# Folding two pairs of weights of the third stage on the chip

## The diff under test

Instead of multiplying by Wq and then by the routers, one product of the two is made once, before the first sequence, and each sequence multiplies by that. The same is done with the leaf values and the output weight. For each sequence the product with Wq and its copy to SBUF go, and so do the two products with the leaf values and their copy. The last product now takes the 256 leaf probabilities in two halves of 128, so it has four products of 128 columns where it had two, and it moves to another place in TensorE's order.

```diff
         def pe(k):
+            def folded():
+                p.matmul(PS[:, 5, 0:GATES], fq[:, :], rt[:, :], start=True, stop=True)
+                for c in range(2):
+                    mm = p.matmul(PS[:, 5, SEQ + c * P:SEQ + (c + 1) * P], lv[:, c, :], wo[:, :], start=True, stop=True)
+                mm.then_inc(folded_mm.sem)
             def tx(s):
-                    p.wait_ge(*r_in.at(s - 1))
+                    p.wait_ge(*lT_in.at(s - 1))
-            def fproj(s):
-                p.wait_ge(*xnT_in.at(s))
-                p.matmul(PS[:, 6, 0:SEQ], fq[:, :], xnT[:, s % 2, :], start=True, stop=True).then_inc(f_mm.sem)
             def gproj(s):
-                p.wait_ge(*f_in.at(s))
+                p.wait_ge(*xnT_in.at(s))
+                if s == 0:
+                    p.wait_ge(*rt_in.at(0))
                 for t in range(TILES):
-                    mm = p.matmul(PS[:, 6, t * SEQ:t * SEQ + GATES], fqT[:, t * P:t * P + P], rt[:, :], start=True, stop=True)
+                    mm = p.matmul(PS[:, 6, t * SEQ:t * SEQ + GATES], xnT[:, s % 2, t * P:t * P + P], rt[:, :], start=True, stop=True)
-            def rproj(s):
-                p.wait_ge(*lT_in.at(s))
-                for c in range(2):
-                    mm = p.matmul(PS[:, 6, 0:SEQ], lv[:, c, :], lpT[:, c, :], start=(c == 0), stop=(c == 1))
-                mm.then_inc(r_mm.sem)
             def weighted(s, u):
-                                  start=(u == 0 and c == 0), stop=False, skip_group_check=True)
+                                  start=(u == 0 and c == 0), stop=(u % 2 == 1 and c == 2 * G - 1), skip_group_check=True)
             def project(s):
-                p.wait_ge(*r_in.at(s))
+                p.wait_ge(*lT_in.at(s))
+                if s == 0:
+                    p.wait_ge(*lv_in.at(0))
                 for t in range(TILES):
-                    mm = p.matmul(PS[:, 7, t * P:(t + 1) * P], rT[:, t * P:t * P + P], wo[:, :], start=False, stop=True, skip_group_check=True)
+                    for c in range(2):
+                        mm = p.matmul(PS[:, 7, t * P:(t + 1) * P], lpT[:, c, t * P:t * P + P], lv[:, c, :], start=False, stop=False, skip_group_check=True)
             if k == NSEQ:
                 weighted(k - 1, 3)
-                project(k - 1)
                 return
+            if k == -1:
+                folded()
             scores(k, 0)
             scores(k, 1)
             weighted(k - 1, 1)
             weighted(k - 1, 2)
             scores(k, 2)
             leaves(k)
             weighted(k - 1, 3)
-            rproj(k)
-            project(k - 1)
             scores(k, 3)
             tx(k + 1)
             turn_p(k, 0)
-            fproj(k + 1)
             queries(k + 1)
             gproj(k + 1)
             turn_p(k, 1)
             weighted(k, 0)
             keys(k + 1)
+            project(k)
             values(k + 1, 0)
             turn_p(k, 2)
...
         def act(k):
-            def fturned(s):
-                a.activation(fqT[:, :], PS[:, 6, 0:SEQ], ACT.Copy).then_inc(f_in.sem)
+            def folded():
+                a.wait_ge(*folded_mm.at(0))
+                a.activation(rt[:, :], PS[:, 5, 0:GATES], ACT.Copy).then_inc(rt_in.sem)
+                a.activation(lv[:, :, :], PS[:, 5, SEQ:2 * SEQ].rearrange("p (c n) -> p c n", c=2), ACT.Copy).then_inc(lv_in.sem)
-            def rturned(s):
-                a.activation(rT[:, :], PS[:, 6, 0:SEQ], ACT.Copy).then_inc(r_in.sem)
+            if k == -1:
+                folded()
             lturned(k)
-            rturned(k)
             xt(k + 1)
             exponent(k, 2)
-            fturned(k + 1)
             ln(k + 2)
```

More of the change, by code:

```diff
@@ L1260, in L2 @@
         yield
-        for to, fr in ((wq[:, :], d["L2_attn_Wq_T"]), (wk[:, :], d["L2_attn_Wk_T"]), (wv[:, :], d["L2_attn_Wv_T"]), (fq[:, :], d["L2_ffn_Wq_T"]),
-                       (rt[:, :], d["L2_ffn_routers_T"]), (lv[:, :, :], d["L2_ffn_leaf_values"].rearrange("(c p) d -> p c d", p=P)),
+        for to, fr in ((wq[:, :], d["L2_attn_Wq_T"]), (wk[:, :], d["L2_attn_Wk_T"]), (wv[:, :], d["L2_attn_Wv_T"]), (fq[:, :], d["L2_ffn_Wq"]),
+                       (rt[:, :], d["L2_ffn_routers_T"]), (lv[:, :, :], d["L2_ffn_leaf_values_T"].rearrange("d (c p) -> d c p", p=P)),
                        (wo[:, :], d["L2_ffn_Wout_w_T"]), (bo[:, :], row(d["L2_ffn_Wout_b"], P))):
@@ L1268, in L2 @@
             "st_in:2", "mv_in:2", "lnv", "rstd", "xn_out:2", "xn_turned", "xnT_in", "x_kept")
-        q_mm, k_mm, v_mm, f_mm, q_in, k_in, v_in, f_in = self.signals("q_mm", "k_mm", "v_mm:2", "f_mm", "q_in", "k_in", "v_in:2", "f_in")
+        q_mm, k_mm, v_mm, q_in, k_in, v_in = self.signals("q_mm", "k_mm", "v_mm:2", "q_in", "k_in", "v_in:2")
+        folded_mm, rt_in, lv_in = self.signals("folded_mm", "rt_in", "lv_in")
         scored, s_max, s_sub, s_exp, s_sum, s_inv, p_turned, pT_in, o_mm = self.signals(
@@ L1273, in L2 @@
         g_mm, g_exp, g_ln, g_right, g_left, level = self.signals("g_mm", "g_exp", "g_ln", "g_right", "g_left", f"level:{DEPTH}")
-        l_turned, lT_in, r_mm, r_in, w_mm, x_done = self.signals("l_turned", "lT_in", "r_mm", "r_in", "w_mm", "x_done")
+        l_turned, lT_in, w_mm, x_done = self.signals("l_turned", "lT_in", "w_mm", "x_done")
         RING = ('S0', 'S1', 'S2', 'S3', 'Q', 'K', 'V0', 'V1')
@@ L1311, in tx, with gproj @@
                 if s:
-                    p.wait_ge(*r_in.at(s - 1))
+                    p.wait_ge(*lT_in.at(s - 1))
                 p.transpose(PS[:, 6, 0:P], xn[:, 0, :], ident[:, :])
                 p.transpose(PS[:, 6, P:SEQ], xn[:, 1, :], ident[:, :]).then_inc(xn_turned.sem)
-            def fproj(s):
+            def gproj(s):
                 if not seq(s):
@@ L1319, in fproj @@
                 p.wait_ge(*xnT_in.at(s))
-                p.matmul(PS[:, 6, 0:SEQ], fq[:, :], xnT[:, s % 2, :], start=True, stop=True).then_inc(f_mm.sem)
-            def gproj(s):
-                if not seq(s):
-                    return
-                p.wait_ge(*f_in.at(s))
+                if s == 0:
+                    p.wait_ge(*rt_in.at(0))
                 for t in range(TILES):
-                    mm = p.matmul(PS[:, 6, t * SEQ:t * SEQ + GATES], fqT[:, t * P:t * P + P], rt[:, :], start=True, stop=True)
+                    mm = p.matmul(PS[:, 6, t * SEQ:t * SEQ + GATES], xnT[:, s % 2, t * P:t * P + P], rt[:, :], start=True, stop=True)
                 mm.then_inc(g_mm.sem)
@@ L1481, in xt @@
                     a.wait_ge(*v_mm.all(s - 2))
-                    a.wait_ge(*f_mm.at(s - 2))
+                    a.wait_ge(*g_mm.at(s - 2))
                 a.activation(xnT[:, s % 2, :], PS[:, 6, 0:SEQ], ACT.Copy).then_inc(xnT_in.sem)
-            def fturned(s):
[L1486 to L1490, removed]
-                a.activation(fqT[:, :], PS[:, 6, 0:SEQ], ACT.Copy).then_inc(f_in.sem)
+            def folded():
+                a.wait_ge(*folded_mm.at(0))
+                a.activation(rt[:, :], PS[:, 5, 0:GATES], ACT.Copy).then_inc(rt_in.sem)
+                a.activation(lv[:, :, :], PS[:, 5, SEQ:2 * SEQ].rearrange("p (c n) -> p c n", c=2), ACT.Copy).then_inc(lv_in.sem)
             def gate_exp(s):
@@ L1517, in lturned @@
                 if s:
-                    a.wait_ge(*r_mm.at(s - 1))
+                    a.wait_ge(*w_mm.at(s - 1))
                 a.activation(lpT[:, :, :], PS[:, 6, :].rearrange("p (c n) -> p c n", c=2), ACT.Copy).then_inc(lT_in.sem)
-            def rturned(s):
[L1522 to L1526, removed]
-                a.activation(rT[:, :], PS[:, 6, 0:SEQ], ACT.Copy).then_inc(r_in.sem)
             def taken(s, to, mm, done, x):
@@ L1759, in L2 @@
         vv = self.sb("vv", [P, 2, TILES, H * P])
-        fqT = self.sb("fqT", [P, SEQ])
         gt = self.sb("gt", [P, TILES, LEAVES])
@@ L1776, in L2 @@
         lpT = self.Z[:, 9:11, 1:]
-        rT = self.Z[:, 15, 1:]
         self.part.x_done = x_done
@@ L3329, in laid_out @@
                                                   (2, ("Wq", "Wk", "Wv"))) for w in ws}
-    how.update(L0_attn_Wp=padded, L1_ffn_b1=cols(4), L2_ffn_Wq=turn, L2_ffn_routers=turn, L2_ffn_Wout_w=turn,
+    how.update(L0_attn_Wp=padded, L1_ffn_b1=cols(4), L2_ffn_routers=turn, L2_ffn_leaf_values=turn, L2_ffn_Wout_w=turn,
                L3_attn_in_proj_w=turn, L3_attn_x_proj_w=cols_t(2), L3_attn_dt_proj_w=turn,
```

## The program it belongs to

```python
# third block, second half: xn is the normalised input
q     = xn @ Wq.T                            # 128 -> 128
gate  = sigmoid(q @ routers.T)               # 255 gates for each token
lp    = leaf_probs(gate)                     # 256 products of gates along the tree's paths
r     = lp @ leaf_values                     # 256 -> 128
ffn   = r @ Wout_w.T + Wout_b
x     = x + attention(xn) + ffn
```

## The kernel as it stood

| quantity | value |
|---|---|
| device time, median of 3 (lowest to highest) | 4618.05 us (4612.4 to 4628.29) |
| time of the profiled execution | 4615.32 us |
| span of the profile | 4614.0 us |
| TensorE (PE) busy | 4353.3 us, 94% |
| VectorE (DVE) busy | 3712.9 us, 80% |
| GpSimd (POOL) busy | 3650.9 us, 79% |
| ScalarE (ACT) busy | 3235.8 us, 70% |
| mean granted TensorE clock | 0.985 of full |

### One profiled run, no edit

How to read it: one execution, slowest core, us unless ns; L and a number is a source line. 1 busy time by engine, 2 the same in 40 slices (tenths; PEclk the granted TensorE clock), 3 DMA queues, 4 the chain that set the end, 5 groups by cost and what they waited for, 6 DMA issues and landing times.

```text
span 4614.0 us, 141541 instructions
## 1 busy us (share of the span) xinstructions
PE 4353.3 (94%) x56640; PEld 2935.0 (64%) x56640; DVE 3712.9 (80%) x5128; ACT 3235.8 (70%) x6002; POOL 3650.9 (79%) x1951
## 2 busy tenths in 40 slices
PE   7889899978887999999999999999999999999998
PEld 4556688854443666666666666666666666666665
DVE  6874466659998788888888888888888888888885
ACT  4666656557775677777777777777777777777775
POOL 2223344459997999989999999999999899999993
PEclk9999999989999999999999999999999999999998
DMA  2000000013331222332323323332233322322222
GB/s 82 2 2 2 2 1 1 1 77 159 156 161 53 61 66 66 73 70 64 70 63 75 74 60 70 74 72 64 61 69 73 73 63 64 80 67 68 61 65 54
DMA packets 164390, 290.70 MB, mean 63 GB/s; under 512 B 44063, under 2 KB 61350, under 8 KB 159654
## 3 DMA queue, kind: packets, MB, share of 16 engines
q1 hardware_dynamic: 162310, 281.40, 23.4%
q10 hardware_dynamic: 1440, 0.24, 0.0%
HBM read 90.16 MB, written 2.62 MB: 20 GB/s over the span
## 4 chain that ended last, share of the span: by engine, by line
PE 56%; DVE 4%; issue 4%; DMA 2%; ACT 1%; POOL 1%; SPq 1%; DVEq 0%; ACTq 0%; POOLq 0%
PE ps L2629 18%; PE ps L2687 8%; PE ps L2699 7%; PE ps L2644 7%; PE ps L2660 5%; PE ps L2673 3%; PE ps L2725 3%; PE ps L2741 3%; PE ps L2732 3%; DMA L3f_vw<-L3f_v 2%; DVE L3f_ss L3024 1%; DVE L3f_raw L3041 1%; PE ps L2706 1%; PE ps L2712 1%; SPq L2475 0%
## 5 line engine op out<-in xcount | busy, mean ns | idle before, releaser
L3224 POOL TENSOR_TENSOR L3f_t<-L3f_raw,L3f_rot 128x1024 f32<-128x1024 f32 x384 | 1085.5, 2827 | 198.9 <-DVE L3f_raw L3041 194.2
L2629 PE MATMUL ps<-L3f_wqkv,all_z 128*128 128x512 f32 x2304 | 1146.9, 604 | 9.9 <-DVE L3f_raw L3041 8.9
L3241 POOL TENSOR_TENSOR L3f_raw<-L3f_raw,L3f_t 128x1024 f32<-128x1024 f32 x384 | 914.8, 2382 | 7.5
L3233 POOL TENSOR_TENSOR L3f_raw<-L3f_raw,L3f_rot 128x1024 f32<-128x1024 f32 x384 | 910.0, 2370 | 7.5
L2840 ACT ACTIVATE L3f_sqr<-ps 128x512 f32<-128x512 f32 x768 | 452.5, 596 | 267.4 <-PE ps L2629 264.4
L3041 DVE TENSOR_TENSOR L3f_raw<-ps,L3f_ri 128x512 f32<-128x512 f32 x768 | 498.6, 686 | 159.9 <-ACT L3f_ri L2850 151.2
L3024 DVE TENSOR_REDUCE L3f_ss<-L3f_sqr 128x8 f32<-128x512 f32 x768 | 515.0, 679 | 105.8 <-ACT L3f_sqr L2840 100.2
L2644 PEld LDWEIGHTS ps<-all_ident,L3f_raw 128*128 128x128 f32 x3072 | 362.8, 141 | 306.9 <-issue 271.8
L2629 PEld LDWEIGHTS ps<-L3f_wqkv,all_z 128*128 128x128 f32 x2304 | 393.4, 191 | 229.7 <-issue 176.3
L2644 PE MATMUL ps<-all_ident,L3f_raw 128*128 128x128 f32 x3072 | 473.5, 277 | 9.1 <-POOL L3f_raw L3241 3.9
L2687 PEld LDWEIGHTS ps<-L3f_pT,L3f_vw 128*64 128x64 f32 x12288 | 377.5, 139 | 101.1 <-issue 82.5
(11 more groups left out here) (332 smaller groups left out, 8623.9 us busy)
## 6 DMA issues: line engine op xcount, KB each, us to landing
L3f_vw<-L3f_v SPq DMA_DIRECT2D x1344, 128.0 KB, 2.4
L3a_Bs<-L3a_rows SPq DMA_DIRECT2D x16, 2048.0 KB, 7.2
L3a_Cs<-L3a_rows SPq DMA_DIRECT2D x16, 2048.0 KB, 11.7
L3f_vw<-L3f_v SPq DMA_DIRECT2D x192, 64.0 KB, 2.5
L3f_wqkv<-in_L_ffn_Wqkv SPq DMA_DIRECT2D x24, 256.0 KB, 3.8
L3f_wqkv<-in_L_ffn_Wqkv SPq DMA_DIRECT2D x6, 512.0 KB, 4.5
L3f_wo<-in_L_ffn_Wo SPq DMA_DIRECT2D x48, 64.0 KB, 2.3
out<-all_x SPq DMA_DIRECT2D x8, 256.0 KB, 3.1
```

What stands on the lines that cost most here:

```text
L2629: p.matmul(PS[:, j % 3, :], Z[:, u % NSEQ, t * P:t * P + P], w, start=True, stop=True).then_inc(proj.sem)
L3224: g.tensor_tensor(t.rearrange("p h (b e) -> p h b e", b=2), r.rearrange("p h (b e) -> p h b e", b=2)[:, :, ::-1, :], w[:, 1, :].rearrange( ...
L3233: g.tensor_tensor(r, r, w[:, 0, :].unsqueeze(1).broadcast_to((P, H, HD)), ALU.mult).then_inc(cosined.sem)
L3241: g.tensor_tensor(r, r, t, ALU.add).then_inc(rotated.sem)
```

## Measured

Change in run time: -0.44%.

| | before | after |
|---|---|---|
| device time, median of 7 (lowest to highest) | 4618.05 us (4611.99 to 4628.29) | 4598.18 us (4592.87 to 4603.85) |
| ratio after / before, 95% interval | | 0.9956 (0.9942 to 0.9969) |
| span of the profile | 4614.0 us | 4596.2 us |
| TensorE busy, matmul instructions | 4353.3 us, 56640 | 4338.5 us, 56614 |
| VectorE, GpSimd, ScalarE busy | 3712.9, 3650.9, 3235.8 us | 3713.9, 3650.2, 3226.4 us |

The change made the kernel 0.44% faster. Between the two profiled executions TensorE is busy for 14.8 us less and ScalarE for 9.4 us less; VectorE and GpSimd differ by 1.0 and 0.7 us. TensorE's busy time also varies by itself: in a second profiled execution of the kernel before it was 4359.1 us.

The account below looks back on a forecast made before the run. The prediction took TensorE to bound the third stage: 1.30 us go and 0.45 to 0.54 us come per sequence, net about 0.8 us, 13 us over 16 sequences. 4618 - 13 = 4605 us, range 4597 to 4614 us.

Parts of the forecast that it names:

- What bounds the stage: Third stage: TensorE sets the pace, busy 100.00 in 100 us, so a product that goes is time that goes.
- The price of the products: TensorE, each sequence: 1.30 us of products go, 0.45 to 0.54 us come, net about 0.8 us.
- The other engines keep up: Third stage: turned probabilities are ready before TensorE asks, the turn shortens by only 0.8 us, VectorE is at 70%.
- The rival of the prediction: Third stage: late probabilities, TensorE waits about 1 us a turn, folding blocks the start; 4623 us, slower given 0.05.
- The copies are worth nothing by themselves: Third stage: the two copies that ScalarE loses give no gain by themselves.
- The start: Before the first sequence: folding costs three more products and two dependent copies, an estimate of 1 us, partly hidden.
- The last turn and the drain: Third stage's end: loses a little to its chain of turn, copy, product; output product no longer at its end; unsized.
- The gain reaches the end: After the third stage: the barrier carries the gain, 13 us in the sum, through to the kernel's end.

## Looking back

### Why the prediction was right, and by how much it was low

The main cause of the gain is that TensorE, which the third stage never lets rest, has less to do. A steady turn, which handles one sequence, went from 25.34 to 24.49 us. With only the gates folded it took 24.91 us, with only the leaves folded 24.93 us. With three unused products of the removed size put back into the changed kernel, and no copy with them, it took 25.80 us. That kernel's median was 4620.44 us, against 4623.36 us of the kernel before in the same comparison (ratio 0.9985 to 1.0007); the changed kernel had 4598.18 us against 4618.05 us.

The forecast was 4605 us in a range of 4597 to 4614 us, from 16 sequences with 0.8 us less each. The steps, one by one:

- **What bounds the stage.** The prediction said TensorE, from its 100.00 busy us in 100. That held: after the change it is again busy for 100.00, and the turn got shorter by just what its products cost.
- **The price of the products.** 1.30 us were to go and 0.45 to 0.54 us to come, net 0.8 us a sequence. Putting the removed shapes back cost 1.30 us a turn. The eight instructions of the new output product take 0.89 us where four took 0.54, which is 0.35 us more. Another 0.09 us came where the weighted values are now followed by scores (1.88 us from start to start, 1.79 before). Together 0.44 us came, at the lower end of what was foreseen, and the net is 0.85 us. The Trainium skill, FP8 and Floating Point Precision, section TensorE Precision Notes, says that true FP32 takes four passes, and the Trainium skill, TensorE: Matmul & The Clock Gate, section "Wait — 56ns, not 53.3ns?", gives 55.6 ns for a matmul of 128 columns at 2.4 GHz. By these two pages a product is an estimate of 0.222 us; the trace agrees, with 1.79 us for eight products of the weighted values, 0.224 each.
- **The other engines keep up.** It held in the steady turns, whose lengths are 24.49 or 24.50 us throughout, with no wait before the moved output product. The rival of the prediction, late probabilities that make TensorE wait 1 us a turn, did not come. Its price was not the difference of its own terms: 1 us of waiting less 0.8 us saved is 0.2 us a turn, not the 0.3 us that gave 4623 us.
- **The copies are worth nothing by themselves.** Right: ScalarE was busy for 9.4 us less, and the gain vanished with the products put back, though the copies stayed out.
- **The start.** The prediction named 1 us for the folding, partly hidden, and left it out of its sum. It cost nothing: the three products ran while TensorE waited for the first normalised input, whose wait fell from 3.18 to 2.22 us, and from the first transposes to the first scores the kernel became 0.41 us faster, about the price of the query product that went there too.
- **The last turn and the drain.** The last turn was to lose a little and to gain by having the output product no longer at its end. It gave 1.52 us, of which 0.39 us lie behind the last weighted values (from their start to the residual 2.54 us before, 2.15 after).
- **The gain reaches the end.** Behind the third stage's last residual the two profiled executions took 3635.2 and 3635.3 us.

What was sized too low is therefore small in the third stage. The 14 steady turns gave 11.9 us where 14 times 0.8 us are 11.2. The start, the first turn (24.57 against 24.01 us, both with 3.4 us at 1.2 GHz) and the last turn with the drain gave 0.41 + 0.56 + 1.52 = 2.5 us, where the prediction had only the two remaining sequences, 1.6 us, and nothing for the edges. Together the third stage gives 14.4 us; the prediction had 13 us.

The medians say more than that, 20 us in the first comparison (ratio 0.9942 to 0.9969, that is 14 to 27 us) and 18 us in the second (12 to 25 us). The other kernels also came out faster than their turns say, by more than the start, the first and the last turn add (2.5 us in the changed kernel):

| kernel | faster than the kernel before, from the ratio (95% interval) | of it in the 14 steady turns |
|---|---|---|
| only the gates folded | 13 us (7 to 18) | 6.0 us |
| only the leaves folded | 17 us (11 to 22) | 5.9 us |
| both folded, three products put back | 2 us (-3 to 7) | -6.3 us |
| both folded, first comparison | 20 us (14 to 27) | 11.9 us |
| both folded, second comparison | 18 us (12 to 25) | 11.9 us |
| the kernel before again | 0 us (-4 to 5) | 0 us |

So the halves add up in a steady turn but not in the medians, 13 + 17 us against 18 to 20. What makes the difference isn't settled. It isn't in the steady turns, which agree with the prices of their products to 0.01 us. A part of it goes with TensorE's clock elsewhere. Of 33 executions of the kernel before, the 11 with a mean granted clock of 0.983 or less took 4626 us on average and the 10 with 0.985 or more 4618 us. In the comparison of the halves, the executions of the kernel before had 0.9839 on average, those with the gates folded 0.9851 and those with the leaves folded 0.9860. But the kernel with the products put back had 0.9841, and in the second comparison the changed kernel had 0.9838 and the kernel before 0.9841, so the clock isn't all of it.

How far single executions of one program differ, the two profiled ones of the kernel before show, with 4614.0 and 4627.0 us. Of these 13.0 us, 4.9 us arose ahead of the third stage's first transposes and 10.2 us behind its last residual (3635.2 and 3645.3 us), while the third stage was 2.0 us shorter in the longer execution. Ahead of the stage the clock was lower in it. The busy rows of 300 to 540 us, first of the execution with 4614.0 us, then of the other, have 0.99 and 0.96 as granted clock:

```profile
300.00:540.00 240.00, 216.22 (x2991) 153.69 (x2989) 121.25 (x258) 162.76 (x339) 66.24 (x79) 0.99 0.01 2
```

```profile
300.00:540.00 240.00, 220.42 (x2978) 156.53 (x2976) 119.07 (x250) 161.49 (x335) 64.40 (x77) 0.96 0.01 2
```

The measured 4598.18 us lies 1.2 us above the low end of the predicted range. The mechanism and the third stage's part of the gain were foreseen; some 4 to 6 us of the medians' gain were not, and no run explains them.

### What to carry to other kernels

Where one engine shows no idle time in a stage, price each group by the distance between the starts of neighbours, subtract what goes, add what comes, and multiply by the turns: here 1.30 us gone and 0.44 come gave the turn's 0.85 us to a hundredth. Work that runs once is free if it falls into a wait, as the folding did. And before a difference at one place of two profiles is given to the change, look whether the granted clock differs there and take a second profile of the same program: here 2.8 of 17.8 us went with the clock.

### What the runs showed of the hardware

The length of the stretch at 1.2 GHz behind the same idle gap differs between executions of one program: 10.2 and 3.4 us in the first turn of the kernel before, with the same products and waits. The Trainium skill, TensorE: Matmul & The Clock Gate, section "What's actually happening", says that one kernel has differing numbers of slow matmuls at its start from run to run; these two executions show the like in the middle of a kernel. The stretch in the first turn of all eight profiles:

| kernel | leaf products and their wait in the first turn | at 1.2 GHz |
|---|---|---|
| before, two executions | yes | 10.2 and 3.4 us |
| only the gates folded | yes | 3.4 us |
| three products put back in every turn | yes | 10.2 us |
| leaf products put back in the first turn | yes | 3.4 us |
| changed, two executions | no | 3.4 and 3.4 us |
| only the leaves folded | no | 6.8 us |

Neither order of work fixes the length. Both stretches of 10.2 us fell to kernels with the leaf products in this turn, two of five against none of three, so these eight profiles can't say whether those products make the long one more frequent.

The last turn and its drain show the same for one order of work. The changed kernel and the one with the leaf products put back in the first turn have the same program there, with an idle gap of 3.4 us on TensorE in both. Behind it the clock was at 1.2 GHz for 10.3 us in the first and for 3.4 us in the second, and from the first scores of the last turn to the last residual they took 40.87 and 38.72 us. The same eight instructions of the next stage, first in the changed kernel, then in the other:

```profile
950.46 3.46 PE L1924 MATMUL ps<-L3a_xmT,L3a_wc 128*128 128x256 f32 x8
953.76 0.27 PE L1922 MATMUL ps<-L3a_oneb,L3a_bb 128*128 128x256 bf16 x1
```

```profile
951.72 1.89 PE L1933 MATMUL ps<-L3a_xmT,L3a_wc 128*128 128x256 f32 x8
953.45 0.27 PE L1931 MATMUL ps<-L3a_oneb,L3a_bb 128*128 128x256 bf16 x1
```

They took 3.30 and 1.73 us from start to start. The 2.15 us between 40.87 and 38.72 us are more than the 1.52 us that the change gave at this place; the latter compares two executions with 10.3 us at 1.2 GHz in both.
